# Graph attention layer on one core: older batch first in the prologue, last group's sum kept in PSUM

**Trace summary.** One profiled execution on the slowest core, in us unless ns is written; L12 is line 12 of the kernel. 1 busy time (PEld: TensorE's weight loads), 2 busy tenths in 40 slices (PEclk: granted clock), 3 DMA queues, 4 the chain that ended last, 5 costly groups with the idle time before them and its releaser, 6 DMA issues.

```text
span 2176.6 us, 65487 instructions
## 1 busy us (share of the span) xinstructions
PE 1948.1 (90%) x20917; PEld 1871.7 (86%) x20917; DVE 1870.3 (86%) x5702; ACT 1484.7 (68%) x3684; POOL 1529.6 (70%) x1583
## 2 busy tenths in 40 slices
PE   5648999999999999999999999999999999999996
PEld 4548989998899988999999989999998899988996
DVE  6638988898888989898889898998898888989895
ACT  2325777777777777777777777777777777777774
POOL 1067777777777777777777777777777777777760
PEclk8669999999999999999999999999999999999997
DMA  3433343333333334444343334333333333333430
GB/s 115 138 114 114 118 120 117 119 118 117 117 118 118 116 118 120 122 121 121 120 118 118 117 118 119 117 118 118 119 117 118 117 117 118 118 118 120 124 96 8
DMA packets 156133, 250.93 MB, mean 115 GB/s; under 512 B 51776, under 2 KB 116416, under 8 KB 156096
## 3 DMA queue, kind: packets, MB, share of 16 engines
q1 hardware_dynamic: 105920, 147.62, 22.1%
q0 software_dynamic: 50176, 102.86, 16.4%
HBM read 236.51 MB, written 13.83 MB: 115 GB/s over the span
## 4 chain that ended last, share of the span: by engine, by line
issue 34%; PE 33%; DVE 15%; ACT 14%; DMA 2%; SPq 1%; ACTq 1%; DVEq 0%; POOL 0%; POOLq 0%
PE pag L520 17%; ACT mt L711 5%; PE pmt L514 3%; PE pz L497 3%; DVE zl L845 3%; DVE zl L838 3%; PE pz L499 3%; ACT zr L649 2%; PE pz L506 2%; PE pch L607 2%; DMA px<-x_in 2%; PE pch L555 2%; ACT off L661 2%; DVE scan L865 1%; PE pnd L537 1%
## 5 line engine op out<-in xcount | busy, mean ns | idle before, releaser
L439 POOL DMA_INDIRECT gx<-xl_tab,edg x1568 | 1521.9, 971 | 583.6 <-issue 477.2
L497 PE MATMUL pz<-w_e,ea 128*128 128x128 f32 x3136 | 564.2, 279 | 16.0 <-issue 16.0
L699 ACT ACTIVATE m<-m 128x1792 f32<-128x1792 bf16 x112 | 393.2, 3511 | 141.2 <-PE pag L520 139.7
L497 PEld LDWEIGHTS pz<-w_e,ea 128*128 128x128 f32 x3136 | 452.7, 193 | 16.5 <-issue 16.4
L499 PE MATMUL pz<-gx,ident 128*128 128x128 f32 x2240 | 436.3, 277 | 0.0
L520 PE MATMUL pag<-msg,m 128*128 128x136 f32 x3136 | 388.7, 282 | 2.2 <-DVE msg L1012 2.2
L520 PEld LDWEIGHTS pag<-msg,m 128*128 128x128 f32 x3136 | 375.2, 192 | 2.4 <-DVE msg L1012 2.3
L838 DVE SCALAR_TENSOR_TENSOR zl<-pz,zr 128x512 f32<-128x512 f32 x336 | 198.5, 591 | 179.7 <-ACT zr L649 179.7
L499 PEld LDWEIGHTS pz<-gx,ident 128*128 128x128 f32 x2240 | 343.3, 194 | 0.0
L506 PE MATMUL pz<-xrw,mt 128*128 128x128 bf16 x4704 | 337.2, 220 | 0.0
L506 PEld LDWEIGHTS pz<-xrw,mt 128*128 128x128 bf16 x4704 | 302.7, 98 | 5.4
(11 more groups left out here) (152 smaller groups left out, 3177.0 us busy)
## 6 DMA issues: line engine op xcount, KB each, us to landing
ea<-ea_t_in SPq DMA_DIRECT2D x112, 896.0 KB, 4.7
gx<-xl_tab,edg POOLq DMA_INDIRECT x1568
xq<-x_in SPq DMA_DIRECT2D x112, 64.0 KB
xw<-x_in SPq DMA_DIRECT2D x112, 64.0 KB
out_rows<-ob SPq DMA_DIRECT2D x112, 64.0 KB
px<-x_in SPq DMA_DIRECT2D x33, 192.0 KB, 2.3
xl_tab<-pf SPq DMA_DIRECT2D x33, 192.0 KB, 1.9
drow<-dst_row_in SPq DMA_DIRECT2D x112, 56.0 KB
```

The lines of the kernel that those rows point to most:

```text
L439: pool.indirect_dma_start(out=gx[:, j, c, :], out_offset=None, in_=xl_tab, in_offset=bass.IndirectOffsetOnAxis(ap=edg[:, j, 0, c:c + 1], a ...
L497: pe.matmul(pz[:, q % 2, k], ea[:, (j - 1) % 2, (c0 + k) * P:(c0 + k + 1) * P], w_e[:], start=k == 0, stop=False)
L699: nc.scalar.activation(m32[:, i], m16[:, (j - 1) % UN].rearrange("p n c -> p c n")[:, 0:CH], ACT.Copy).then_inc(a_m32, 1)
```

**Old kernel.**

| what | value |
|---|---|
| time, median of 3 | 2177.6 us (2174.39 to 2177.92) |
| profiled execution: time, span | 2178.34 us, 2176.6 us |
| busy share PE, DVE, ACT, POOL | 90%, 86%, 68%, 70% |
| batches in the trace | pass until 108 us; the items come behind |
| one batch's weight loads at about 71 us: transposes, products | 0.50 us, 1.40 us |
| the same at about 82 us | 0.31 us, 0.75 us |
| `leaky` on 128x512 at 1000 to 1500 us: from `pz`, from `zl` | 673 ns, 685 ns mean |

**Computes.**

```python
h = layer_norm(x, ln1_w)
xl = h @ lin_l_w.T + lin_l_b            # per node; made in the prologue
xr = h @ lin_r_w.T + lin_r_b
z = leaky_relu(xl[src] + xr[dst] + edge_attr @ lin_edge_w.T, 0.2)
logits = einsum('ehc,hc->eh', z, att)   # then a softmax over the edges of one target
attn_out = segment_sum(xl[src] * alpha, dst) + attn_bias
x1 = x0 + attn_out                      # x0: the input rows
y = x1 + relu(layer_norm(x1, ln2_w) @ fc_w.T) @ proj_w.T
out = layernorm(x0 + y)
```

**Patch.** In the prologue each engine's step for batch b holds work of batch b and of older ones. PE took the transposes of b and then the products of b-1; now the products come first. ACT copied b out and then took the statistics of b-1; now these come first. DVE took the statistics of b and then scaled b-2; now it scales b-2 first. The stores and loads of SyncE stay as they were (store b-4, then load b). In the items `add_xl` writes its sum over its input in `pz` and not into `zl`, and the `relu` and `leaky` of that group read `pz`.

```diff
             def p_step(b, t, s, lo, hi):
-                if lo <= 0 < hi:
-                    pe.wait_ge(px_loaded[s], t * 16 + 16)
-                    if not (isinstance(b, int) and b < UP):
-                        pe.wait_ge(p_ht, b - (UP - 1))
-                    for n in range(NB):
-                        ins = pe.transpose(p_bank[s][:, n * P:(n + 1) * P], px[:, s, n], ident[:])
-                    ins.then_inc(p_tr, 1)
                 if lo <= 1 < hi:
                     k = (s - 1) % UP
                     pe.wait_ge(p_ht, b)
...
                     ins.then_inc(p_mm, 1)
+                if lo <= 0 < hi:
+                    pe.wait_ge(px_loaded[s], t * 16 + 16)
+                    if not (isinstance(b, int) and b < UP):
+                        pe.wait_ge(p_ht, b - (UP - 1))
+                    for n in range(NB):
+                        ins = pe.transpose(p_bank[s][:, n * P:(n + 1) * P], px[:, s, n], ident[:])
+                    ins.then_inc(p_tr, 1)
...
             def xl_step(b, t, s, lo, hi):     # ACT
-                if lo <= 0 < hi:
-                    flipped(b, s)
                 if lo <= 1 < hi:
...
+                if lo <= 0 < hi:
+                    flipped(b, s)
...
             def xl_step(b, t, s, lo, hi):     # DVE
+                if lo <= 2 < hi:
+                    if not (isinstance(b, int) and b < UP + 2):
+                        dve.wait_ge(xl_stored[(s - 2) % UP], (t + (s - 2) // UP) * 16)
+                    dve.wait_ge(p_rstd, b - 1)
+                    scaled_rows(b, s)
                 if lo <= 0 < hi:
...
-                if lo <= 2 < hi:
-                    if not (isinstance(b, int) and b < UP + 2):
-                        dve.wait_ge(xl_stored[(s - 2) % UP], (t + (s - 2) // UP) * 16)
-                    dve.wait_ge(p_rstd, b - 1)
-                    scaled_rows(b, s)
...
-                nc.scalar.activation(zr[:, c0:c0 + n], zl[:, c0:c0 + n] if q in SUMMED else pz[:, q % 2, 0:n],
-                                     ACT.Relu).then_inc(a_relu, 1)
+                nc.scalar.activation(zr[:, c0:c0 + n], pz[:, q % 2, 0:n], ACT.Relu).then_inc(a_relu, 1)
...
-                V.tensor_tensor(zl[:, c0:c0 + n], pz[:, q % 2, 0:n], gx[:, (j - 1) % UN, c0:c0 + n], ALU.add).then_inc(v_sum, 1)
+                V.tensor_tensor(pz[:, q % 2, 0:n], pz[:, q % 2, 0:n], gx[:, (j - 1) % UN, c0:c0 + n], ALU.add).then_inc(v_sum, 1)
...
-                V.scalar_tensor_tensor(zl[:, c0:c0 + n], zl[:, c0:c0 + n] if q in SUMMED else pz[:, q % 2, 0:n],
+                V.scalar_tensor_tensor(zl[:, c0:c0 + n], pz[:, q % 2, 0:n],
```

**After the run.** The edit hardly moved the run time (+0.37%).

| | median, us | range | ratio to before, 95% interval |
|---|---|---|---|
| before | 2177.46 (7 runs) | 2174.39 to 2177.92 | |
| changed | 2185.04 (7 runs) | 2181.55 to 2185.75 | 1.0037 (1.0026 to 1.0048) |

What follows compares the result with a forecast made beforehand. The prediction took a wait for the load, no engine, to bound the prologue. About 6 us less there and 1 to 2 us in the items, summed as 7 to 8 us less, gave 2170 us, range 2160 to 2179.

Steps and rivals of the forecast that it cites:

- The old limit: Prologue before the change: a wait for the load bounds it, two batches per round trip of 5.5 us, 2.75 us a batch.
- VectorE's need of about 2.1 us a batch: Prologue: VectorE (DVE) alone needs about 2.1 us a batch.
- The new ring: Changed prologue: transposes to copy 0.95 us, copy 0.49, products up to 1.40; about 2.8 us a batch at low clock.
- The clock: Prologue: granted clock 0.66 means a third of the time at 2.4 GHz, two thirds at 1.2 GHz; 2.55 us a batch.
- the third at 2.1 us: Prologue: the third of the time at 2.4 GHz, where the ring is below VectorE's about 2.1 us a batch.
- The other side: Prologue: serial ring keeps TensorE at 1.2 GHz, semaphore hops bring 3.1 us a batch, 2188 us; chance of slower 0.10.
- the forecast gain of the prologue: Prologue: 2.55 us a batch, 0.2 us less, over some 31 batches 6 us less.
- The items: Items, last group: no wait moves, relu reading PSUM takes 590 for 619 ns; 1 to 2 us less over 112 items.
- the 12 ns forecast for the last group: Items, last group: leaky loses 12 ns.
- The assumption that a sum with PSUM output costs the same: Items, last group: the sum costs the same with its output in PSUM.

**Why the prediction was wrong.**

The prediction was a faster kernel, 2170 us; it became slower, 2185.04 for 2177.46 us.

**Main cause.** With the products of batch b-1 in front of the transposes of b, TensorE can start the next transposes only when ScalarE has copied the last ones and TensorE has multiplied them. In that ring TensorE ran at 1.2 GHz through all 33 batches (none of its transposes' and products' matmuls took less than 420 ns, against 272 ns for the shortest before, at 2.4 GHz), and a batch took 2.91 us where it had taken 2.74. The loss needs both, the ring and the low clock. With TensorE's new order alone in the old kernel the time was 2184.67 us against 2176.01, the whole loss. With two extra products per batch put into the wait of the changed kernel, TensorE ran at 2.4 GHz, the same ring took 1.92 us for 2.86, and the kernel took 2158.54 us. With TensorE's old order and only the other two engines' new ones there is no ring, and in a stretch at 1.2 GHz (the six weight loads of the products 1.40 us) the transposes still followed each other in 2.10 us. What in TensorE's work decides the clock stays open.

**The old limit: right.** The prediction said that before the change two batches pass per round trip of load, statistics, scaling, store and next load, 2.75 us a batch, and that scaling first cuts this. With the new order of ScalarE and VectorE alone a batch took 2.20 us and the kernel 2159.52 us, 16.5 us less.

**VectorE's need of about 2.1 us a batch: right.** VectorE set the pace in both kernels that came out faster than the one before: 2.20 us a batch with only ScalarE's and VectorE's new orders, 2.11 us with the two extra products. In both, from 60 us on, two of three steps took 2.02 us and the third about 0.45 us more; what that is stays open.

**The new ring: right as a mechanism, a little small.** The serial path of transposes, copy and products was priced at about 2.8 us at the low clock, as 0.95, 0.49 and 1.40 us. The changed kernel shows 1.09, 0.54 and 1.23 us, 2.86 in one batch (at 73 to 76 us), and 2.91 on average. So the sum was nearly right because two terms too small and one too large made up for each other.

**The clock: the step that failed.** The prediction took the old prologue's mean granted clock, 0.66, as one third of the time at 2.4 GHz, and kept that third for the new prologue: 2.55 us a batch. But the clock isn't a property of the stretch that a reordering leaves alone; it follows what TensorE does. In the new ring TensorE stayed at the low level for the whole prologue, and the third at 2.1 us was lost. 30 batches at 2.91 us instead of 2.55 are about 11 us, most of the 15 us between forecast and result. The Trainium skill states the direction under "TensorE: Matmul & The Clock Gate", section "What's actually happening": the throttled state is the default, and activity releases it. The kernel with the two extra products per batch agrees: more matmuls in the same ring, and the median of the transposes' matmuls fell from 422 to 273 ns.

**The other side: right, and given too small a chance.** The prediction named this very case as the strongest way to slower, a serial ring that keeps TensorE at 1.2 GHz, with 3.1 us a batch and 2188 us. It came at 2.91 us and 2185 us. A chance of 0.10 for slower rested on nothing but the kept clock. The ring at low clock was no shorter than the old pace even by the prediction's own sum (2.8 against 2.75 us), so the forecast gain of the prologue hung on the clock alone, and the chances should have said so.

**What wasn't in the sum: the start and the end.** Before, the first loads are there together, and the third batch's transposes start at 21.7 us; in the ring they start at 24.6, so 2.9 us are lost ahead of the steady pace. 30 batches at 0.17 us more are 5.2 us. At the end 1.1 us come back: from the last batch's transposes (103.9 and 112.0) to the first gather (114.5 and 121.5) it is 10.6 us before and 9.5 after. Together 2.9 + 5.2 - 1.1 = 7.0 us, the delay of the first gather.

**The items: a small gain forecast, none found.** 1 to 2 us were expected from the relu that reads PSUM. It did get shorter (588 for 619 ns), but nothing waits for ScalarE there (no idle time before `leaky`, in either kernel). On VectorE the sum took 692 for 683 ns, and `leaky`, the step behind it, gained nothing to make up for that: 678 ns on average over its three groups of 512, before 677, where the 12 ns forecast for the last group would have made it 673. The assumption that a sum with PSUM output costs the same was good to 9 ns. The in-place sum alone, with the prologue of before, measured 2176.57 against 2176.01 us, ratio 1.0001 (0.9991 to 1.0011).

**What to carry to other kernels.**

"Oldest work first" paid here where the older work frees a buffer (the scaling that releases store and load: 16.5 us less, with ScalarE's new order in the same run). It cost 8.7 us on the engine whose newer work feeds a chain that comes back to it through another engine: TensorE should issue the transposes before it waits for the copy of the last ones. Before such a reordering, write down for each engine what it waits for and look for a path that leaves it and returns within one step. Price a TensorE ring at the low clock first, and take the high clock only from a trace of that ring itself; one part of a change can hide a gain of another (here 16.5 us), so time the parts alone.

**What the runs showed of the hardware.**

- The PEclk column can read 1.00 where TensorE works at its low level: in the changed prologue it says 1.00 while the matmuls take 420 to 422 ns, as at 0.50 in the kernel before. The Trainium skill, "TensorE: Matmul & The Clock Gate", section "Seeing it yourself", warns that the clock gate's trace events have been observed to be unreliable; the 1.00 beside 420 ns agrees with that. The duration of one matmul form, compared between stretches, is the surer sign.
- Idle time alone doesn't tell the clock. With ScalarE's and VectorE's new orders alone TensorE idled as long in a batch (from 66 to 76 us its weight loads stood idle for 0.92 to 1.33 us before the transposes) but was granted 0.91 from 60 to 80 us, and its matmuls were short there; in the slow ring it idled 1.0 us and stayed at 1.2 GHz. What tells these apart wasn't tested. The window of the first of these kernels (busy of PE, PEld, DVE, ACT and POOL, then PEclk, DMA share, GB/s):

```profile
60.00:80.00 20.00, 12.84 (x86) 11.04 (x85) 16.26 (x84) 9.22 (x29) 0.00 (x0) 0.91 0.58 178
```

- More work made the kernel faster: the changed kernel with two unused products a batch is about 25 us faster than without: 17.5 us below the kernel before, measured beside it, where the changed kernel was 7.6 us above it (2158.54 and 2185.04 us).
